# Class rows compared in 16 bits, token products over 128 partitions, and one matrix power moved ahead of the class count

## The chip, the core and the metric

The kernel runs on one core of a Trainium2 chip. The metric is device time in microseconds, from one launch to its end, as the median of several executions. PE is the matrix engine (TensorE), DVE the vector engine, ACT the scalar engine, POOL the GpSimd engine, SP the engine that issues most transfers.

## The reference

A small vision tower. 64 images of 96x96 become 64 tokens each of 64 features (a two-level Haar transform, resized to 8x8, seven maps times a weight `tok_W`), and a class token is put in front: 4160 nodes. Four state-space layers run over each image's tokens, then a graph attention over 262144 edges sends each node through experts.

```python
h = _L0_tok_ref(x, L0_tok_W, L0_tok_b)
h = jnp.concatenate([jnp.broadcast_to(cls_tok, ...), h], axis=1)
h = h + _L0_attn_ref(_layernorm(h), Win, ..., A, Bm, Cm, Dm)   # four state-space layers
h = h + _L0_ffn_ref(_layernorm(h), W_gat, ..., edge_index)      # graph attention and experts
# in _L0_ffn_ref: edges whose ends lie in the 4160 nodes count, others clip or drop
a = leaky_relu(a_src[src] + a_dst[dst]); ee = exp(a - segment_max(a, dst))
agg = segment_sum(h[src] * ee / denom[dst], dst)
```

Few edges have both ends among the nodes, so the kernel's first work is to find them and to sort them by destination.

## The kernel before

**Finding the edges (DVE).** The 262144 edges lie as 128 x 2048 keys. DVE takes the largest keys of each partition (`take_round`, `extract_dve`, lines 1065 to 1132) into `lkey_tab`. `classes_dve` (line 1134) then divides each key into a class, 0 to 127, which says which partition of the sorted list the edge belongs to, and the rest of the key. Classes are 32-bit numbers in `cls_tab`; places without a key get a class outside that range.

**Class rows and the class count.** For each of the first 160 columns (`RCOLS`) `classes_dve` spreads a class row: 128 places of 16 bits, one where the class stands. It does 16 columns (`BLK`) with one compare (`class_rows`, line 1168) of `cls_tab` and the 16-bit `iota_h`, in ten blocks, each with a step of the semaphore `ohs_ok`. The rows lie in `ohs`, one row after another. The wait on `tok_mm` ahead of them (line 1158) keeps them off the buffers of the token products. On PE `edges_pe` (line 746) adds up the rows with 160 products with the identity (line 754), each block behind its `ohs_ok`, and closes the sum (line 766, semaphore `cnt_ev`). `starts_dve` (line 1170) copies the counts out and works out where each class begins; POOL waits for the same `cnt_ev`.

**Tokens (PE, ACT, POOL).** Line 1945 maps image rows, line 1951 image columns, with 16 images to each of four products; ACT (line 1820) puts the result into `y2`, 32 partitions: 4 groups of 8 kinds of column. POOL's `spread_weights` (line 851) builds the weights `tokwd` from `tokw` and the pattern `pick`, a tile for each of the 4 groups. Line 1959 makes the tokens in four parts, each the sum of four products over 32 partitions: 16 products of 512 columns, which the trace counts as 32 records.

**Layer weights (PE, ACT).** `prep_weights` transposes the weights; `prep_powers` (line 828) squares the matrices `A` step by step, each step waiting for ACT's `kernel_step`; `prep_convolutions` (line 843) makes the convolutions of the layers, which `kernel_step(13)` (lines 878, 879) evacuates. PE's order is written out by hand: tokens, weights, powers 0 to 3, the class count with the work on the places behind it, powers 4 and 5, convolutions, then the layers. ACT's is: steps 0 to 12, the first norm's `root(1)` (squares on line 712, root on 714), step 13, then the layers.

**Layers and routing.** Beside four layers and two linear maps, the listed edges are routed to their places. DVE's `ranks_of` (line 1224) finds each column's place, 160 compares with a sum, 32 columns (`BIG`) in each of five stretches. POOL's `scale_rows` (lines 932 to 939) multiplies each class row by two parts of the key: line 935 into `lo_rows`, line 938 in place in `ohs`; 16 columns form a group, ten groups in all. ACT's `rank_steps_act` (line 614) makes the steps. PE's `route_group` (lines 790, 792) takes the scaled rows as weights; `ROUTED_AT` says which groups come after which linear map: none, 0, 1 and 2, 3 and 4, 5 and 6, 7 to 9. ACT's steps for a group wait for the group two before it to be routed.

**Last-edge count.** Later, in the expert stage, DVE makes 16-bit rows with a compare (lines 515, 517) in runs of four columns (`HRUN`), and PE multiplies them (line 568) with a step of four elements between columns.

**Gathers.** Behind the last norm POOL fetches source rows one column at a time (line 915), from about 311 us to 535 us; the scores and the output follow.

Of the kernel before, what the change touches and what calls it, by code (L numbers as in the profile page):

```python
# [15 lines left out]
F16 = mybir.dt.float16  # L16
# [85 lines left out]
def constants():  # L102
    eye = np.eye(P, dtype=np.float32)
    before = np.triu(np.ones((P, P), np.float32), 1)
    pick = np.zeros((32, 8), np.float32)
    pick[np.arange(32), np.arange(32) % 8] = 1
    wave = wavelet_operator()
    order = [8 * g + 4 * q + i for g in range(4) for i in range(4) for q in range(2)]
    step = np.zeros((THI, DHI), np.float32)
    step[np.arange(DHI) + 1, np.arange(DHI)] = 0.5  # L110
    step[np.arange(DHI), np.arange(DHI)] = -0.5
    return {"c_step": step, "c_eye": eye, "c_before": before, "c_pick": pick, "c_wave": wave,
            "c_waver": np.ascontiguousarray(wave[:, order])}


def tower(nc, x, cls_tok, tok_W, tok_b, Win, bin_, Wout, bout, A, Bm, Cm, Dm, W_gat, att_src, att_dst,
          b_gat, ln_gamma, ln_beta, W1, b1, W2, b2, edge_index, c_step, c_eye, c_before, c_pick, c_wave,
          c_waver, out):
    with ExitStack() as ctx:
# [44 lines left out]
        pick = sb("pick", [32, 8])  # L164
# [14 lines left out]
        y2 = early[0:32, IMAGES * (SIDE + 32):IMAGES * (SIDE + 64)].rearrange("p (m b) -> p m b", b=IMAGES)  # L179
# [5 lines left out]
        tokwd = prep_room(32, 4, 8, H)  # L185
# [7 lines left out]
        tokw = prep_room(32, 4, H)  # L193
# [60 lines left out]
        ohs = early[:, 0:RCOLS * P // 2].bitcast(F16).rearrange("p (j c) -> p j c", c=P)  # L254
# [234 lines left out]
        for m, (g, gc) in enumerate(MAPS):  # L489
            weight_dmas.append((tokw[gc * 8:gc * 8 + 8, g, :], rep(tok_W[m], 8)))  # L490
# [254 lines left out]

        def edges_pe(pe):
# [40 lines left out]
        def route_group(pe, hi_rows, lo_rows_, steps):  # L787

            for j in range(RBLK):
                pe.matmul(bank6[:, 0:CW + 1], hi_rows[:, j, :], steps[:, j, 0:CW + 1], start=False, stop=False,  # L790
# [5 lines left out]
        def route_pe(pe, g):  # L796

            pe.wait_ge(scaled_ok, g + 1)
            pe.wait_ge(pos_ok, g + 1)
            route_group(pe, ohs[:, g * RBLK:(g + 1) * RBLK, :], lo_rows[:, g % LO_RING], rank_steps[g % 2])  # L800

        def route_more_pe(pe):

            nbig = nc.tensor.value_load(ctl[0:1, 2:3], min_val=1, max_val=ECOL // BIG)
            with pe.If(nbig > R_BIG):
                with pe.Fori(R_BIG, nbig) as i:
                    for q in range(BIG // RBLK):
                        pe.wait_ge(scaled_ok, i * (BIG // RBLK) + (q + 1))
                        pe.wait_ge(pos_ok, i * (BIG // RBLK) + (q + 1))
                        route_group(pe, oh[:, q, :, :], lo_rows[:, q], rank_steps[q])  # L810
# [40 lines left out]
        def spread_weights(pool):  # L851
# [3 lines left out]
            for g in range(4):  # L855
                pool.tensor_tensor(tokwd[:, g, :, :], mid(tokw[:, g, :], 8), bc(pick[:, :], H), ALU.mult)
# [75 lines left out]
        def scale_rows(pool, hi_rows, lo_rows_, c):  # L932

            for j in range(RBLK):
                pool.tensor_scalar(lo_rows_[:, j, :], hi_rows[:, j, :], klo[:, c + j:c + j + 1], 0.0, ALU.mult, ALU.add)  # L935
            pool.drain()
            for j in range(RBLK):
                pool.tensor_scalar(hi_rows[:, j, :], hi_rows[:, j, :], khi[:, c + j:c + j + 1], 0.0, ALU.mult, ALU.add)  # L938
            pool.drain().then_inc(scaled_ok, 1)

        def first_rows_pool(pool, g):
# [6 lines left out]
            scale_rows(pool, ohs[:, g * RBLK:(g + 1) * RBLK, :], lo_rows[:, g % LO_RING], g * RBLK)  # L948

        def route_more_pool(pool):  # L950

            nbig = nc.gpsimd.value_load(ctl[0:1, 2:3], min_val=1, max_val=ECOL // BIG)
            with pool.If(nbig > R_BIG):
                with pool.Fori(R_BIG, nbig) as i:
                    await_then_pass(pool, more_ok, i - (R_BIG - 1), pool_passed)
                    key_parts(pool, rloc[:, BIG:2 * BIG], BIG)
                    for q in range(BIG // RBLK):
                        scale_rows(pool, oh[:, q, :, :], lo_rows[:, q], q * RBLK)
# [175 lines left out]
        def classes_dve(v, nwide, nbig):  # L1134

            v.wait_ge(pool_c, 1)
            with v.Fori(0, nwide) as i:
# [666 lines left out]
        def _(act):  # L1804
# [13 lines left out]
            for i in range(4):  # L1818
                act.wait_ge(x_cols, i + 1)
                act.activation(y2[:, :, 16 * i:16 * i + 16].rearrange("n m b -> n b m"),  # L1820
                               wide[0:32, i * 512:i * 512 + 512].rearrange("n (b m) -> n b m", m=32),
                               ACT.Copy).then_inc(x_cols_out, 1)
# [62 lines left out]
        def _(pool):  # L1885
            pool.memset(tokw[:, :, :], 0.0)
# [13 lines left out]
            pool.iota(iota_h[:, :], [[1, CW]], base=0, channel_multiplier=0, allow_small_or_imprecise_dtypes=True)  # L1900
            pool.iota(halves[:, :], [[1, CW + 1]], base=0, channel_multiplier=0, allow_small_or_imprecise_dtypes=True)
# [36 lines left out]
        def _(pe):  # L1938
# [11 lines left out]
            for i in range(4):  # L1950
                pe.matmul(wide[0:32, i * 512:i * 512 + 512], wave[:, :],  # L1951
                          y1[:, 16 * i:16 * i + 16, :], start=True, stop=True).then_inc(x_cols, 1)
# [215 lines left out]
```

## Time and profile before

| what | value |
|---|---|
| median of 3 runs | 603.62 us (603.37 to 604.2) |
| profiled execution | 602.39 us |
| its span | 600.6 us |
| busy, share of the span | DVE 83%, POOL 61%, PE 56%, ACT 41% |
| mean granted clock of PE | 0.667 |

Times in the trace count from the first instruction. The chain of waits is followed back from the last instruction to what released each step. A granted clock of 1.00 is 2.4 GHz, 0.50 is 1.2 GHz. The timeline merges like instructions that follow each other on an engine into one row, with their count.

### The profile page before, as it was taken

How to read it: one execution, taken by the hardware profiler on the slowest of the kernel's cores; microseconds unless marked ns; L12 is line 12 of the kernel's file. 1: busy time of each engine (PE TensorE's matmuls, PEld its weight loads, DVE VectorE, ACT ScalarE, POOL GpSimd, SP SyncE). 2: the span in 40 equal slices, each digit the busy share in tenths (PEclk: the TensorE clock that was granted, in tenths of full speed). 3: DMA queues.
4: the chain of work that ended last, by engine and by line, in shares of the span. 5: the costliest groups of instructions: out<-in, count | busy, mean ns of one | idle time of the engine just before them, and what ended most of it. 6: DMA issues, size and time to landing. Idle time of an engine off the chain costs nothing.

```text
span 600.6 us, 7985 instructions
## 1 busy us (share of the span) xinstructions
PE 333.5 (56%) x2188; PEld 259.8 (43%) x2188; DVE 498.9 (83%) x1577; ACT 244.7 (41%) x604; POOL 365.8 (61%) x551
## 2 busy tenths in 40 slices
PE   0577998864638393706789999977687300000000
PEld 0572348754537393706665565755465200000000
DVE  3997879799999999997777999999995389525886
ACT  0112011042676767556722225986894200000333
POOL 3080000499999999940027777777776778877720
PEclk9998555866959586957855555686696555555555
DMA  9600000030000000000334333222122383112111
GB/s 259 124 6 1 0 2 0 3 140 2 0 2 1 1 2 0 1 1 1 73 72 104 45 45 46 30 37 29 21 38 26 81 257 112 7 10 61 11 41 35
DMA packets 39146, 25.93 MB, mean 43 GB/s; under 512 B 33130, under 2 KB 37179, under 8 KB 37815
## 3 DMA queue, kind: packets, MB, share of 16 engines
q1 hardware_dynamic: 31047, 22.68, 14.0%
q0 software_dynamic: 6304, 2.43, 5.1%
q10 hardware_dynamic: 1744, 0.25, 0.3%
q8 instruction: 18, 0.29, 0.2%
q14 instruction: 33, 0.27, 0.1%
HBM read 13.99 MB, written 11.35 MB: 42 GB/s over the span
## 4 chain that ended last, share of the span: by engine, by line
POOL 33%; DVE 30%; issue 12%; PE 12%; DVEq 4%; ACT 4%; DMA 2%; POOLq 1%; ACTq 0%; SPq 0%
POOL late L915 28%; DVE oh L1224 10%; POOL key L998 5%; PE wide L1959 4%; DVE xc L890 3%; DVE s L887 2%; DVE key L1073 2%; DVE u L900 2%; PE bank L754 2%; DVE s L894 1%; DVE key L1069 1%; DMA late<-in_edge_index 1%; ACT sq L712 1%; PE wide L1951 1%; ACT key L614 1%
## 5 line engine op out<-in xcount | busy, mean ns | idle before, releaser
L915 POOL DMA_INDIRECT late<-node_tab,srci x164 | 169.0, 1030 | 101.7 <-issue 101.7
L938 POOL TENSOR_SCALAR spread_room<-spread_room,key 128x128 f16<-128x128 f16 x160 | 77.6, 504 | 1.6 <-issue 1.6
L649 PEld LDWEIGHTS wide<-w,oh 128*128 128x128 f32 x264 | 50.0, 282 | 45.2 <-issue 32.3
L935 POOL TENSOR_SCALAR late<-spread_room,key 128x128 f16<-128x128 f16 x160 | 66.1, 434 | 2.0 <-issue 2.0
L555 ACT ACTIVATE spread_room<-wlin,iota 128x160 bf16<-128x160 bf16 x198 | 64.7, 422 | 0.0
L721 PE MATMUL wide<-eye,u 128*128 128x128 f32 x112 | 23.6, 394 | 69.7 <-DVE u L900 61.7
L649 PE MATMUL wide<-w,oh 128*128 128x64 f32 x264 | 56.0, 379 | 6.4 <-ACT oh L688 6.4
L1224 DVE SCALAR_TENSOR_TENSOR oh<-iota,late 128x128 f16<-128x128 f32 x160 | 58.3, 428 | 0.0
L640 PE MATMUL wide<-uT,w 64*128 64x512 f32 (+1 forms) x72 | 55.8, 898 | 1.2 <-DVEq L2080 1.2
L721 PEld LDWEIGHTS wide<-eye,u 128*128 128x128 f32 x112 | 20.9, 211 | 71.8 <-DVE u L900 63.6
L921 POOL TENSOR_SCALAR key<-tabs 128x160 f32<-128x160 f32 x1 | 0.3, 323 | 68.0 <-PE bank L766 68.0
L688 ACT ACTIVATE oh<-wide,b1c 128x512 f32<-128x512 f32 (+1 forms) x36 | 23.2, 647 | 41.3 <-PE wide L640 41.3
L1577 DVE COPY_PREDICATED late<-tabs,bank 128x768 f32<-128x768 uint16 x33 | 33.7, 1022 | 2.5
L1945 PE MATMUL wide<-waver,spread_room 96*96 96x32 f32 x128 | 20.7, 348 | 21.2 <-DMA pick<-c_pick 21.2
L515 DVE TENSOR_SCALAR spread_room<-bank 128x192 bf16<-128x192 bf16 x192 | 31.9, 246 | 0.2
L1945 PEld LDWEIGHTS wide<-waver,spread_room 96*96 96x96 f32 x128 | 20.6, 280 | 21.2 <-DMA pick<-c_pick 21.2
L614 ACT ACTIVATE key<-halves,key 128x193 f16<-128x193 f16 x80 | 28.6, 443 | 0.6 <-PE bank L792 0.6
L614 ACT ACTIVATE spread_room<-halves,key 128x193 f16<-128x193 f16 x80 | 28.2, 450 | 0.0
L677 ACT ACTIVATE late<-late 128x512 f32<-128x512 f32 (+1 forms) x2 | 1.0, 523 | 66.3 <-DVEq L1597 66.3
L1959 PE MATMUL wide<-spread_room 32*128 32x512 f32 x32 | 26.3, 1014 | 1.1 <-ACT spread_room L1820 1.1
L737 PE MATMUL wide<-wlin,uT 128*128 128x128 f32 x192 | 26.3, 287 | 0.0
L658 ACT ACTIVATE uT<-wide 128x512 f32<-128x512 f32 x28 | 16.6, 597 | 23.7 <-PE wide L721 23.7
(355 smaller groups left out, 911.6 us busy)
## 6 DMA issues: line engine op xcount, KB each, us to landing
spread_room<-ye_tab SPq DMA_DIRECT2D x4, 1056.0 KB, 11.5
ye_tab<-oh SPq DMA_DIRECT2D x64, 64.0 KB
late<-node_tab,srci POOLq DMA_INDIRECT x164, 4.0
spread_room<-in_x SPq DMA_DIRECT2D x4, 576.0 KB, 10.4
late<-in_edge_index SPq DMA_DIRECT2D x2, 1024.0 KB, 6.5
tab_save<-tabs SPq DMA_DIRECT2D x1, 2048.0 KB, 6.3
scan_tab<-late SPq DMA_DIRECT2D x1, 1536.0 KB, 5.7
h<-h_tab SPq DMA_DIRECT2D x1, 1056.0 KB, 8.1
```

The lines of the kernel that those rows point to most:

```text
L555: m = act.activation(hl[:, d], codes, ACT.Sign, bias=iota[:, d:d + 1], scale=-1.0)
L614: m = act.activation(rank_steps[g % 2][:, j, 0:CW + 1], halves[:, :], ACT.Sign, bias=rloc[:, c:c + 1], scale=-1.0)
L640: pe.matmul(wide[:, (k % 2) * 512:(k % 2) * 512 + n], w1[lo:lo + 64, e, :], rhs, start=True, stop=True).then_inc(hid_mm, 1)
L649: last = pe.matmul(wide[:, (2 + b) * 512 + H * r4:(2 + b) * 512 + H * r4 + H], hidT[:, b, P * r4:P * r4 + P], w2[:, e, :], start=True, sto ...
L721: last = (pe.transpose(wide[:, 128 * i:128 * i + 128], u[:, 2 * i:2 * i + 2, :], eye[:, :]) if i < 16 else pe.transpose(wide[0:64, 2048:20 ...
L915: pool.indirect_dma_start(gath[:, l, :], None, node_tab, bass.IndirectOffsetOnAxis(ap=srci[:, l:l + 1], axis=0)).then_inc(signal, 16)
L935: pool.tensor_scalar(lo_rows_[:, j, :], hi_rows[:, j, :], klo[:, c + j:c + j + 1], 0.0, ALU.mult, ALU.add)
L938: pool.tensor_scalar(hi_rows[:, j, :], hi_rows[:, j, :], khi[:, c + j:c + j + 1], 0.0, ALU.mult, ALU.add)
L1224: v.scalar_tensor_tensor(unused[:, j, :], iota[:, 0:P], cls[:, j:j + 1], base[:, :], ALU.is_equal, ALU.mult, accum_out=ranks[:, j:j + 1])
L1577: v.copy_predicated(adst[:, :, :], mid(place_m[:, s, :].bitcast(U16), HEADS), bc(node_dst[:, s, :], CW))
L1945: last = pe.matmul(wide[0:SIDE, (i % 4) * 512 + 32 * k:(i % 4) * 512 + 32 * k + 32], xs[:, 4 * i + k, :], waver[:, :], start=True, stop=True)
L1959: last = pe.matmul(wide[:, i * 512:i * 512 + 512], lhs, tokwd[:, g, :, :], start=(g == 0), stop=(g == 3))
```

## The change

The token stage is laid over 128 partitions: the column products take all 64 images and 8 of 32 kinds of column each, ACT puts group g at partitions 32g to 32g + 31 of `y2`, `tokw`, `tokwd` and `pick` have 128 partitions, and four products of 128 partitions make the tokens. Five powers come ahead of the class count and one behind it. ACT's step 13 moves ahead of the first root.

`cls_h` holds the first 160 classes in 16 bits, clamped to -1 and 128, in a room (`cw`) that `classes_dve` has done with. `iota_run` holds each of 0 to 127 four times, in 16 bits. The rows of `ohs` are interleaved in runs of four columns: block, class, column in block. A compare still covers 16 columns. The count on PE, POOL's scaling and the routing read such a row with a step of four elements (`first_row`), and POOL writes the high rows so. Edges beyond the first 160 columns keep the old layout.

```diff
-        y2 = early[0:32, IMAGES * (SIDE + 32):IMAGES * (SIDE + 64)].rearrange("p (m b) -> p m b", b=IMAGES)
+        y2 = early[:, IMAGES * (SIDE + 32):IMAGES * (SIDE + 40)].rearrange("p (m b) -> p m b", b=IMAGES)
-        tokwd = prep_room(32, 4, 8, H)
+        tokwd = prep_room(P, 8, H)
...
         zeros = prep_room(P, 529)
-        tokw = prep_room(32, 4, H)
+        tokw = prep_room(P, H)
+        iota_run = prep_room(P, P * HRUN // 2).bitcast(F16).rearrange("p (c j) -> p c j", j=HRUN)
-        ohs = early[:, 0:RCOLS * P // 2].bitcast(F16).rearrange("p (j c) -> p j c", c=P)
+        ohs = early[:, 0:RCOLS * P // 2].bitcast(F16).rearrange("p (b c j) -> p b c j", c=P, j=HRUN)
+        cls_h = cw[:, 0, :].bitcast(F16)[:, 0:RCOLS]
+        def first_row(j):
+            return ohs[:, j // HRUN, :, j % HRUN]
-                    pe.matmul(bank6[:, 256:384], eye_h[:, :], ohs[:, j, :], start=(j == 0), stop=False,
+                    pe.matmul(bank6[:, 256:384], eye_h[:, :], first_row(j), start=(j == 0), stop=False,
-            route_group(pe, ohs[:, g * RBLK:(g + 1) * RBLK, :], lo_rows[:, g % LO_RING], rank_steps[g % 2])
+            route_group(pe, lambda j: first_row(g * RBLK + j), lo_rows[:, g % LO_RING], rank_steps[g % 2])
-            for g in range(4):
-                pool.tensor_tensor(tokwd[:, g, :, :], mid(tokw[:, g, :], 8), bc(pick[:, :], H), ALU.mult)
+            pool.tensor_tensor(tokwd[:, :, :], mid(tokw[:, :], 8), bc(pick[:, :], H), ALU.mult)
-            scale_rows(pool, ohs[:, g * RBLK:(g + 1) * RBLK, :], lo_rows[:, g % LO_RING], g * RBLK)
+            scale_rows(pool, lambda j: first_row(g * RBLK + j), lo_rows[:, g % LO_RING], g * RBLK)
+            v.tensor_scalar(cls_h, cls_tab[:, 0:RCOLS], -1.0, float(P), ALU.max, ALU.min)
+            v.drain()
             v.wait_ge(tok_mm, 4)
+            runs = BLK // HRUN
             for b in range(RCOLS // BLK):
-                class_rows(v, ohs[:, b * BLK:(b + 1) * BLK, :], cls_tab[:, b * BLK:(b + 1) * BLK]).then_inc(ohs_ok, 1)
+                cls = cls_h[:, b * BLK:(b + 1) * BLK].rearrange("p (b j) -> p b j", j=HRUN)
+                v.tensor_tensor(ohs[:, b * runs:(b + 1) * runs], cls.unsqueeze(2).broadcast_to([P, runs, P, HRUN]),
+                                iota_run[:, :, :].unsqueeze(1).broadcast_to([P, runs, P, HRUN]), ALU.is_equal)\
+                    .then_inc(ohs_ok, 1)
...
-            for n in range(PREP_STEPS - 1):
+            for n in range(PREP_STEPS):
                 kernel_step(act, n)
             root(act, 1)
-            kernel_step(act, PREP_STEPS - 1)
+            pool.iota(iota_run[:, :, :], [[1, P], [0, HRUN]], base=0, channel_multiplier=0,
+                      allow_small_or_imprecise_dtypes=True)
...
-                          y1[:, 16 * i:16 * i + 16, :], start=True, stop=True).then_inc(x_cols, 1)
+                          y1[:, :, 8 * g:8 * g + 8], start=True, stop=True).then_inc(x_cols, 1)
...
             for i in range(4):
-                for g in range(4):
-                    lhs = y2[:, 8 * g + 2 * i:8 * g + 2 * i + 2, :].rearrange("n q b -> n (q b)")
-                    last = pe.matmul(wide[:, i * 512:i * 512 + 512], lhs,
-                                     tokwd[:, g, :, :], start=(g == 0), stop=(g == 3))
-                last.then_inc(tok_mm, 1)
+                lhs = y2[:, 2 * i:2 * i + 2, :].rearrange("n q b -> n (q b)")
+                pe.matmul(wide[:, i * 512:i * 512 + 512], lhs, tokwd[:, :, :], start=True, stop=True)\
+                    .then_inc(tok_mm, 1)
             prep_weights(pe)
-            prep_powers(pe, 0, 4)
+            prep_powers(pe, 0, 5)
             edges_pe(pe)
-            prep_powers(pe, 4, 6)
+            prep_powers(pe, 5, 6)
             prep_convolutions(pe)
```

## Rows read from the trace of the kernel before

**Rows 1.** Chain of waits in order of time, 44 to 130 us: start, length, what.

```profile
55.39 26.29 PE wide L1959 x32
...
100.89 10.83 PE bank L754 x160
```

**Rows 2.** Timeline of DVE: start, length, engine, line, operation, tiles, idle before it.

```profile
83.02 0.29 DVE L1141 TENSOR_SCALAR late<-tabs 128x256 f32 x1 [1.41 <-issue]
...
83.39 0.29 DVE L1028 TENSOR_SCALAR late<-late 128x256 f32<-128x256 f32 x1
...
87.15 22.11 DVE L1168 TENSOR_TENSOR spread_room<-tabs,iota_h 128x2048 f16<-128x2048 f32 x10 [0.26 <-issue]
...
111.81 0.29 DVE L1173 COPY late<-bank 128x128 f32<-128x128 f32 x1 [2.56 <-PE bank L766]
```

**Rows 3.** Timeline of PE, powers, count and convolutions; same columns.

```profile
94.43 0.37 PE L834 MATMUL wide<-spread_room 64*64 64x4 f32 x2 [0.82 <-ACTq L880]
...
98.08 0.38 PE L834 MATMUL wide<-spread_room 64*64 64x8 f32 x2 [0.83 <-ACTq L880]
...
111.56 0.22 PE L766 MATMUL bank<-zero_h,eye_h 128*128 128x128 f16 x1
...
121.12 1.96 PE L847 MATMUL bank<-spread_room 64*128 64x64 f32 x8 [0.38 <-ACTq L880]
```

**Rows 4.** Windows of L754: stretch, length, PE busy, weight loads, granted clock, DMA.

```profile
100.83:104.20 3.37, 3.37 (x32) 3.37 (x33) 0.50 0.00 0
...
104.20:111.80 7.60, 7.52 (x131) 7.35 (x128) 0.97 0.02 4
```

**Rows 5.** Groups of DVE by shape: count, busy us, mean ns, idle before.

```profile
L515 DVE TENSOR_SCALAR spread_room<-bank 128x192 bf16<-128x192 bf16 x192 | 31.9, 246 | 0.2
...
L517 DVE TENSOR_SCALAR spread_room<-bank 128x96 bf16<-128x96 bf16 x3 | 0.6, 193 | 0.0
...
L1224 DVE SCALAR_TENSOR_TENSOR oh<-iota,late 128x128 f16<-128x128 f32 x160 | 58.3, 428 | 0.0
```

**Rows 6.** Windows of L568, the last-edge count; columns as in rows 4.

```profile
381.70:383.90 2.20, 2.20 (x36) 2.20 (x37) 0.50 0.38 52
...
385.00:387.50 2.50, 2.50 (x44) 2.50 (x42) 1.00 0.43 61
```

**Rows 7.** Groups of POOL by shape; columns as in rows 5.

```profile
L935 POOL TENSOR_SCALAR late<-spread_room,key 128x128 f16<-128x128 f16 x160 | 66.1, 434 | 2.0 <-issue 2.0
...
L1062 POOL TENSOR_SCALAR xc<-late 128x2048 f32<-128x2048 int32 x1 | 7.1, 7106 | 0.3 <-issue 0.3
...
L856 POOL TENSOR_TENSOR spread_room<-spread_room,pick 32x512 f32<-32x512 f32 x4 | 4.1, 1038 | 24.1 <-DMA b2r<-in_b 24.1
...
L921 POOL TENSOR_SCALAR key<-tabs 128x160 f32<-128x160 f32 x1 | 0.3, 323 | 68.0 <-PE bank L766 68.0
```

**Rows 8.** Timeline of DVE and POOL in the third layer, 177.4 to 179.2 us.

```profile
177.46 1.61 POOL L935 TENSOR_SCALAR late<-spread_room,key 128x128 f16<-128x128 f16 x4
...
177.72 0.36 DVE L1224 SCALAR_TENSOR_TENSOR oh<-iota,late 128x128 f16<-128x128 f32 x1
...
178.01 0.44 DVE L1224 SCALAR_TENSOR_TENSOR oh<-iota,late 128x128 f16<-128x128 f32 x1
...
178.39 0.45 DVE L1224 SCALAR_TENSOR_TENSOR oh<-iota,late 128x128 f16<-128x128 f32 x1
```

**Rows 9.** Timeline of POOL and PE, last scaled rows and their routing.

```profile
252.37 9.73 POOL L938 TENSOR_SCALAR spread_room<-spread_room,key 128x128 f16<-128x128 f16 x16 [0.16 <-issue]
...
291.88 0.24 PE L790 MATMUL bank<-key,spread_room 128*128 128x193 f16 x1 [3.21 <-ACT key L614]
```

**Rows 10.** Timeline of ACT, the first norm and the last rank steps.

```profile
123.88 2.31 ACT L712 ACTIVATE sq<-xc 128x1024 f32<-128x1024 f32 x2 [2.83 <-DVE xc L890]
...
286.08 5.66 ACT L614 ACTIVATE key<-halves,key 128x193 f16<-128x193 f16 x16 [0.60 <-PE bank L792]
```

More of the change, by code:

```diff
@@ L104, in constants @@
     before = np.triu(np.ones((P, P), np.float32), 1)
-    pick = np.zeros((32, 8), np.float32)
-    pick[np.arange(32), np.arange(32) % 8] = 1
+    pick = np.zeros((P, 8), np.float32)
+    pick[np.arange(P), np.arange(P) % 8] = 1
     wave = wavelet_operator()
@@ L163, in tower @@
         before = sb("before", [P, P])
-        pick = sb("pick", [32, 8])
+        pick = sb("pick", [P, 8])
         wave = sb("wave", [SIDE, 32])
@@ L489, in tower @@
         for m, (g, gc) in enumerate(MAPS):
-            weight_dmas.append((tokw[gc * 8:gc * 8 + 8, g, :], rep(tok_W[m], 8)))
+            weight_dmas.append((tokw[32 * g + gc * 8:32 * g + gc * 8 + 8, :], rep(tok_W[m], 8)))
         for i, w in enumerate([Win] + [Dm[l] for l in range(LAYERS)] + [Wout]):
@@ L785, in clear_chunk_pe, with route_group @@
                 pe.matmul(bank6[:, c:c + P], eye_h[:, :], zero_h[:, :], start=True, stop=False, skip_group_check=True)
-        def route_group(pe, hi_rows, lo_rows_, steps):
+        def route_group(pe, hi_row, lo_rows_, steps):
             for j in range(RBLK):
-                pe.matmul(bank6[:, 0:CW + 1], hi_rows[:, j, :], steps[:, j, 0:CW + 1], start=False, stop=False,
+                pe.matmul(bank6[:, 0:CW + 1], hi_row(j), steps[:, j, 0:CW + 1], start=False, stop=False,
                           skip_group_check=True)
@@ L809, in route_more_pe @@
                         pe.wait_ge(pos_ok, i * (BIG // RBLK) + (q + 1))
-                        route_group(pe, oh[:, q, :, :], lo_rows[:, q], rank_steps[q])
+                        route_group(pe, lambda j: oh[:, q, j, :], lo_rows[:, q], rank_steps[q])
             pe.matmul(bank6[:, 0:P], eye_h[:, :], zero_h[:, :], start=False, stop=True,
@@ L930, in key_parts, with scale_rows @@
             pool.drain()
-        def scale_rows(pool, hi_rows, lo_rows_, c):
+        def scale_rows(pool, hi_row, lo_rows_, c):
             for j in range(RBLK):
-                pool.tensor_scalar(lo_rows_[:, j, :], hi_rows[:, j, :], klo[:, c + j:c + j + 1], 0.0, ALU.mult, ALU.add)
+                pool.tensor_scalar(lo_rows_[:, j, :], hi_row(j), klo[:, c + j:c + j + 1], 0.0, ALU.mult, ALU.add)
             pool.drain()
             for j in range(RBLK):
-                pool.tensor_scalar(hi_rows[:, j, :], hi_rows[:, j, :], khi[:, c + j:c + j + 1], 0.0, ALU.mult, ALU.add)
+                pool.tensor_scalar(hi_row(j), hi_row(j), khi[:, c + j:c + j + 1], 0.0, ALU.mult, ALU.add)
             pool.drain().then_inc(scaled_ok, 1)
@@ L957, in route_more_pool @@
                     for q in range(BIG // RBLK):
-                        scale_rows(pool, oh[:, q, :, :], lo_rows[:, q], q * RBLK)
+                        scale_rows(pool, lambda j: oh[:, q, j, :], lo_rows[:, q], q * RBLK)
         def chunk_pool(pool, t, first=False):
@@ L1817, in _ @@
                                ACT.Copy).then_inc(x_rows_out, 1)
[L1818 to L1821, printed above, removed]
+            for g in range(4):
+                act.wait_ge(x_cols, g + 1)
+                act.activation(y2[32 * g:32 * g + 32, :, :].rearrange("n m b -> n b m"),
+                               wide[0:32, g * 512:g * 512 + 512].rearrange("n (b m) -> n b m", m=8),
                                ACT.Copy).then_inc(x_cols_out, 1)
-            for n in range(PREP_STEPS - 1):
+            for n in range(PREP_STEPS):
                 kernel_step(act, n)
             root(act, 1)
-            kernel_step(act, PREP_STEPS - 1)
             for r in range(LAYERS + 2):
@@ L1885, in _ @@
         def _(pool):
-            pool.memset(tokw[:, :, :], 0.0)
+            pool.memset(tokw[:, :], 0.0)
             pool.memset(win2[:, :, :], 0.0)
@@ L1949, in _ @@
             pe.wait_ge(x_rows_out, 16)
-            for i in range(4):
-                pe.matmul(wide[0:32, i * 512:i * 512 + 512], wave[:, :],
-                          y1[:, 16 * i:16 * i + 16, :], start=True, stop=True).then_inc(x_cols, 1)
+            for g in range(4):
+                pe.matmul(wide[0:32, g * 512:g * 512 + 512], wave[:, :],
+                          y1[:, :, 8 * g:8 * g + 8], start=True, stop=True).then_inc(x_cols, 1)
             pe.wait_ge(x_cols_out, 4)
```

## The prediction

> **What bounds the kernel now.** I read the chain of waits first, then each engine's timeline between 44 and 130 us, then the stage that follows, to see what hangs on the edited code. The execution that was profiled took 602.39 us, 600.6 of them span; the median of the runs is 603.62, or 1.23 above it. I make the sum against the profiled execution and take the difference off the median.
>
> The chain runs through the 16 token products and on through PE to the class count [rows 1]. The reader should not take the 26.3 us of those products for the price of the stage. Two engines race to the class count. DVE finishes picking keys, computes classes from 83.02 to 86.9, and spreads class rows from 87.15 in ten instructions, until about 109.3 [rows 2]. PE finishes the token products at 81.7, goes through weights and four powers, and starts counting at 100.9 [rows 1]; it ends at 111.78, 2.5 us behind DVE's last row, and DVE takes the count at 111.81 after 2.56 us idle [rows 2, 3]. So PE leads by 2.5 us, with DVE close behind: freeing PE alone gives little, halving the class rows alone gives nothing. Both together are worth what the pair of them is.
>
> From 111.81 on everything hangs on that copy: POOL, idle 68.0 us until the same count [rows 7], the places, the norms, the layers, the gathers. I found no transfer or clock later that keeps its own time, so I let the rest shift as a block.
>
> **The change part by part.**
>
> *Token products.* 32 records in 26.29 us are 0.82 each [rows 1], at the granted half clock for most of it. Four products leave eight records: 6.6 us, so PE is done with them near 62.0 in place of 81.7. Weights and four powers took 81.7 to 100.9, or 19.2, and now end near 81.2; the fifth power costs one step, 98.08 - 94.43 = 3.65 [rows 3], so PE is free at 84.8. The moving operand of the column products is now in runs of 8 words; were they twice as long (6 us more), PE would be free near 91, still ahead of most class rows. POOL's spread drops from four instructions of 1.04 to one, and there is one iota more; POOL waited 24.1 us for a transfer ahead of the first and 68.0 us for the count behind it [rows 7]. Both are hidden, and the larger pick table too, since PE's column products wait for DVE's bounds, not for the constants.
>
> *The clamp.* One instruction over 160 columns and its drain. A 256-column step of the same kind takes 83.39 - 83.02 = 0.37 [rows 2]; 160 columns make 0.32. Class rows start at 87.15 + 0.32 = 87.47.
>
> *Class rows.* Ten instructions of 2048 in 22.11 are 2.2 each [rows 2], one element per cycle with one operand in 32 bits. No two-operand compare in 16 bits is in the trace. The one bound is no gain: 2.2. The other comes from the compares of the last-edge count, 16 bits in runs of four as here: 192 columns took 246 ns and 96 took 193 [rows 5], 0.55 ns a column, two per cycle, though with one tensor operand. I take the nearer row, two per cycle: 1.07 + 0.07 = 1.14 each, 11.4 together. The last block ends at 98.9.
>
> *The count on PE.* It starts at the first block, 88.6. In the trace the count began at 0.50, 32 matmuls in 3.37 us, and ran at 0.97 afterwards, 0.056 each [rows 4]; what came before was small products. Started the same way, it has done some 32 by 92, when three to four blocks are there, and needs 0.9 per block from then on against DVE's 1.14. It catches up, and ends 16 x 0.056 = 0.9 behind the last block, plus the closing matmul and its latency, 0.3: 100.1. DVE copies at 100.15. The gain is 111.81 - 100.15 = 11.6.
>
> The count's moving operand now steps 8 bytes. The trace has such reads in the last-edge count: 65 weights and 64 moving columns, both stepped, at 0.062 us a pair, the same at granted 0.50 and at 1.00 [rows 6]. So something other than the array sets that pace. If it is the moving read, a column costs 0.97 ns, a count matmul 0.125, and the count ends at 88.6 + 20 + 0.3 = 108.9: gain 2.9. If it is the load of odd-sized weights, the step costs nothing. The contiguous 128-column row at 0.056 is nearest in size and weights, so I take that and keep 2.9 as an end. The Trainium skill (SBUF - State Buffer, section on the port swizzle) says that reads run at full rate while two accesses fall in one 16-byte line, which a step of 8 bytes just meets; by it the sum stays, by the row's upper end it loses 8.7.
>
> *The moved power and the moved step of ACT.* ACT now does the convolution's evacuation ahead of the first root. Behind the count PE went on from 111.78 to 123.08 with places, two powers and convolutions [rows 3]; 3.65 of that power has moved ahead, so the 7.7 left end at 107.8, and ACT's evacuation near 109. ACT's first Square, queued behind it, came at 123.88 after 2.83 us idle [rows 10], so it will be due near 112.2. Three us cover it; with that cover gone the wait would go straight onto the norm.
>
> *Routing.* The high rows are now stepped weights. By [rows 6] 128 of them cost at most 0.125 us, against 0.08 of moving columns that hide a load. One group of 16 in the last block is on the chain, since ACT's 16 steps wait for it [rows 10]: 0 to 0.7. I take 0.3.
>
> *POOL's scaling.* This is where the layout is paid for. POOL reads 320 times 128 columns at a step of 8 bytes now, and writes 160 so. The trace has no stepped POOL instruction. Below: 160 columns of 4 bytes take 323 ns and 128 of 2 bytes some 400 [rows 7, 8], so POOL's time goes by columns, not bytes, and a step may be free. Above: its slowest row per column is 7106 ns for 2048 [rows 7], 3.5 ns, which would add 0.3 us an instruction. I take nothing, by the row of 4-byte columns. The Trainium skill (GPSIMD Engine Reference, Performance pitfalls for Q7 kernels) puts a cliff at steps of more than 8 bytes, half again per element; 8 bytes is the last free one, so by it the sum stays too.
>
> Sum: 11.6 - 0.3 = 11.3; 602.39 becomes 591.1, the median 592.3.
>
> **The rivals.**
>
> *POOL's step costs (the other side).* DVE's 160 place compares share a port with POOL: the first ones follow at 0.29, the next at 0.38 while POOL's four take 1.61 [rows 8]. The two alternate, so a longer POOL instruction would lengthen DVE's compare by as much, on the chain. An undisturbed one takes 0.34 and a disturbed one 0.445, so the mean of 428 ns [rows 5] says that 0.84 of the 160 are such, 134. From 11.3/134 = 0.084 us an instruction on the gain is gone; at 0.1 the time is 605.7, at the upper bound 632. Against it: the pace by columns above. POOL's end has more room: its last group finishes at 262.1 and is routed at 291.9 [rows 9], 0.09 an instruction.
>
> *PE becomes the bound.* The stepped read, or a clock that stays at 0.50: 160 x 0.107 + 88.6 ends at 106.1, gain 5.7. Time 598 to 601. For it: the pace of [rows 6]; against it: dense 128-row work brought the clock up within this very count [rows 4].
>
> *The compare is between one and two per cycle.* A quarter of the way from 1.14 to 2.2, at 1.4 us a block, the last ends at 101.5 and the time is 594.9. For it: no row shows two 16-bit operands; against it: the rate of [rows 5] with one. The Trainium skill (Vector Engine (DVE) Microarchitecture Reference, section 5.2) has pairs of words that start on an odd word at 1.30 ns where aligned ones take 1.05; the new pattern tile starts on an odd word, behind 529 zeros, but is read as one run; by that page's ratio a block would be 1.4 us, an estimate, and no run here shows it.
>
> *The compare stays at one per cycle.* Then the change does little: rows end at 109.6, PE a block behind them, gain 0.1 to 0.9, time 602.7 to 603.5. Against it: the rate of 0.55 ns.
>
> **How the numbers follow.** Under 0.2% (1.2 us) a difference can't be told from none. Forecast 0.55; slower compare 0.06; PE bound 0.13; POOL's step 0.18, of which 0.09 still gains, 0.02 is level and 0.07 loses; one per cycle 0.05, level; something not seen 0.03, two thirds of it a loss. Faster 0.83 (0.55 + 0.06 + 0.13 + 0.09), same 0.08, slower 0.09. The forecast alone spans 590.8 to 593.5; up to 602.5 it takes in PE's bounds and the mild half of POOL's, and leaves out less than 2 in 10.
>
> **What would show it.** Right: ten compares near 1.14 us, DVE idle about 1.2 us ahead of the copy at about 100, POOL's scaling at means of 434 ns for the low rows as before, place compares at 428 ns. Wrong: compares near 2.2; count matmuls above 0.1 after the clock has risen; POOL's scaling longer, beside place compares that grow with it; ACT's first Square waiting for the convolution; a first norm that begins 11 us earlier while the gathers don't.

## The result, and the profile after

The changed kernel takes 599.75 us (median of ten runs, 598.43 to 602.38) against 603.61 for the kernel before: a ratio of 0.9945, 95% interval 0.9929 to 0.9961. It is faster, by 3.9 us where 11.3 were forecast. In a second series of twelve runs it took 600.16 against 602.47, 0.9955 [0.9932, 0.9979]. The profiled execution of the change is the longest of its ten, 602.38 us with a span of 600.6, while that of the kernel before (602.39) lies 1.2 us under its median; so the traces are read by stages, not by their ends.

First DVE's timeline from the clamp to the copy of the count (start, length, engine, line, operation, tiles, idle before it), which answers to [rows 2]:

```profile
86.77 0.24 DVE L1162 TENSOR_SCALAR late<-tabs 128x160 f16<-128x160 f32 x1 [0.26 <-issue]
87.09 11.44 DVE L1168 TENSOR_TENSOR spread_room<-late,spread_room 128x2048 f16<-128x2048 f16 x10
107.28 0.29 DVE L1183 COPY late<-bank 128x128 f32<-128x128 f32 x1 [8.75 <-PE bank L771]
```

The ten compares take 11.44 us in place of 22.11, 1.14 each. But DVE then sits idle for 8.75 us until PE closes the count, and the copy comes at 107.28, only 4.53 us ahead of 111.81. The chain of waits now has the count in it from its first matmul to its last (it answers to the last of [rows 1]):

```profile
88.46 18.72 PE bank L759 x160
```

That is 0.117 us a matmul. The windows of that line (stretch, length, PE busy, weight loads, granted clock, DMA) show whether the clock did it; they answer to [rows 4]:

```profile
88.40:92.00 3.60, 3.54 (x31) 3.57 (x32) 0.50 0.00 0
92.00:95.00 3.00, 3.00 (x28) 3.00 (x27) 0.58 0.02 5
95.00:99.00 4.00, 4.00 (x37) 3.99 (x35) 1.00 0.00 0
```

Counted by the weight loads, one for each matmul, a matmul takes 3.57/32 = 0.112 us at granted 0.50 and 3.99/35 = 0.114 at 1.00. The clock doubled and the pace did not move. In [rows 4] it went from 0.105 to 0.057 when the clock rose. The only thing that is new for PE is the moving operand, 128 columns at a step of 8 bytes: 0.117/128 is 0.91 ns a column.

PE's and ACT's timelines show the parts that were moved (the first row answers to the first of [rows 1], the fourth to the last of [rows 3], the row of ACT to the first of [rows 10]):

```profile
55.28 3.70 PE L1969 MATMUL wide<-spread_room 128*128 128x512 f32 x8 [1.11 <-ACT spread_room L1830]
...
80.24 0.42 PE L844 MATMUL bank<-spread_room 64*64 64x64 f32 x2
88.46 0.51 PE L759 MATMUL bank<-spread_room,eye_h 128*128 128x128 f16 x3 [7.80 <-DVE spread_room L1168]
...
112.98 1.96 PE L852 MATMUL bank<-spread_room 64*128 64x64 f32 x8 [0.38 <-ACTq L884]
```

```profile
119.75 1.06 ACT L714 ACTIVATE sq<-xc 128x1024 f32<-128x1024 f32 x1 [3.99 <-DVE xc L894]
```

The token products take 3.7 us in place of 26.3, PE is through five powers at 80.7 and waits 7.8 us for DVE's first rows. ACT's first Square waits for DVE's norm, not for the convolution ahead of it.

Last, the stage behind the count. Groups by shape of POOL and of DVE (count, busy us, mean ns, idle before) in the change, for the first of [rows 7] and the last of [rows 5]:

```profile
L942 POOL TENSOR_SCALAR spread_room<-spread_room,key 128x128 f16<-128x128 f16 x160 | 80.8, 659 | 1.6 <-issue 1.6
L939 POOL TENSOR_SCALAR late<-spread_room,key 128x128 f16<-128x128 f16 x160 | 69.4, 456 | 2.3 <-issue 2.3
```

```profile
L1234 DVE SCALAR_TENSOR_TENSOR oh<-iota,late 128x128 f16<-128x128 f32 x160 | 60.0, 439 | 0.0
...
L2067 DVE TENSOR_TENSOR u<-u,sq 128x1024 f32<-128x1024 f32 x4 | 5.6, 1410 | 0.5
L2067 DVE TENSOR_TENSOR u<-u,sq 128x1088 f32<-128x1088 f32 x4 | 5.5, 1370 | 0.0
```

The same adds of the layers, and POOL's high rows, in the kernel before:

```profile
L2058 DVE TENSOR_TENSOR u<-u,sq 128x1088 f32<-128x1088 f32 x4 | 5.1, 1278 | 0.0
L2058 DVE TENSOR_TENSOR u<-u,sq 128x1024 f32<-128x1024 f32 x4 | 5.0, 1256 | 0.5
```

```profile
L938 POOL TENSOR_SCALAR spread_room<-spread_room,key 128x128 f16<-128x128 f16 x160 | 77.6, 504 | 1.6 <-issue 1.6
```

POOL's stepped rows cost 3.3 us more for the low and 3.2 for the high ones, 20 ns an instruction. DVE beside it pays: the place compares take 60.0 in place of 58.3, the two-operand adds 11.1 in place of 10.1. That is 2.7 us on the path. DVE's whole busy time from the copy to POOL's first gather (stretch, length, DVE busy, granted clock, DMA), before and in the change, grows by as much, 2.8:

```profile
111.81:311.28 199.47, 180.43 (x526) 0.73 0.06 19
```

```profile
107.28:310.02 202.74, 183.19 (x526) 0.72 0.06 19
```

The timeline of both engines in the third layer answers to [rows 8]: compares at 0.45 and 0.46 beside POOL's instructions, 0.01 more than before, and one at 0.34 that starts at 177.20, in POOL's pause between 177.12 and its next instruction at 177.29.

```profile
173.94 3.18 POOL L939 TENSOR_SCALAR late<-spread_room,key 128x128 f16<-128x128 f16 x8
...
176.04 0.45 DVE L1234 SCALAR_TENSOR_TENSOR oh<-iota,late 128x128 f16<-128x128 f32 x1
...
176.81 0.46 DVE L1234 SCALAR_TENSOR_TENSOR oh<-iota,late 128x128 f16<-128x128 f32 x1
...
177.20 0.34 DVE L1234 SCALAR_TENSOR_TENSOR oh<-iota,late 128x128 f16<-128x128 f32 x1
```

### The profile page after: what moved, and what is told of

It is laid out like the page before. It is cut to its first block, busy times and chain, and to the rows that moved or that the text cites. A ratio compares the mean times of both kernels' runs of the same rounds, so it can differ in the third digit from the quotient of the medians.

```text
span 600.6 us, 7937 instructions
## 1 busy us (share of the span) xinstructions
PE 320.8 (53%) x2164; PEld 260.2 (43%) x2164; DVE 491.4 (82%) x1578; ACT 245.3 (41%) x604; POOL 371.8 (62%) x549
## 4 chain that ended last, share of the span: by engine, by line
DVE 34%; POOL 33%; issue 13%; DVEq 7%; PE 6%; ACT 3%; DMA 2%; POOLq 1%; SPq 0%; ACTq 0%
POOL late L919 28%; DVE oh L1234 10%; POOL key L1002 5%; PE bank L759 3%; DVE xc L894 2%; DVE s L891 2%; DVE key L1077 2%; DVE u L904 2%; DVE tabs L1130 2%; DVEq L1133 2%; DVE s L898 1%; DVE key L1073 1%; ACT sq L714 1%; DMA late<-in_edge_index 1%; DVE u L2067 1%
## 5 line engine op out<-in xcount | busy, mean ns | idle before, releaser
L942 POOL TENSOR_SCALAR spread_room<-spread_room,key 128x128 f16<-128x128 f16 x160 | 80.8, 659 | 1.6 <-issue 1.6
L939 POOL TENSOR_SCALAR late<-spread_room,key 128x128 f16<-128x128 f16 x160 | 69.4, 456 | 2.3 <-issue 2.3
L1234 DVE SCALAR_TENSOR_TENSOR oh<-iota,late 128x128 f16<-128x128 f32 x160 | 60.0, 439 | 0.0
L723 PEld LDWEIGHTS wide<-eye,u 128*128 128x128 f32 x112 | 21.3, 214 | 81.7 <-DVE u L904 73.7
L739 PEld LDWEIGHTS wide<-wlin,uT 128*128 128x128 f32 x192 | 24.2, 201 | 0.3
## 6 DMA issues: line engine op xcount, KB each, us to landing
spread_room<-ye_tab SPq DMA_DIRECT2D x4, 1056.0 KB, 11.4
```

The costliest lines, as they stand in the source:

```text
L723: last = (pe.transpose(wide[:, 128 * i:128 * i + 128], u[:, 2 * i:2 * i + 2, :], eye[:, :]) if i < 16 else pe.transpose(wide[0:64, 2048:20 ...
L739: return pe.matmul(wide[:, 128 * i:128 * i + 128], uT[:, i, :], wlin[:, w, :], start=True, stop=True)
L939: pool.tensor_scalar(lo_rows_[:, j, :], hi_row(j), klo[:, c + j:c + j + 1], 0.0, ALU.mult, ALU.add)
L942: pool.tensor_scalar(hi_row(j), hi_row(j), khi[:, c + j:c + j + 1], 0.0, ALU.mult, ALU.add)
L1234: v.scalar_tensor_tensor(unused[:, j, :], iota[:, 0:P], cls[:, j:j + 1], base[:, :], ALU.is_equal, ALU.mult, accum_out=ranks[:, j:j + 1])
```

## The experiments

The theory: the step of 8 bytes in the count's moving operand takes 7 of the forecast's 11.3 us, and POOL's step another 2 or 3 behind the count. The rivals: the count is slow for its clock or for what DVE does beside it; time is given back later in any case. Every kernel was timed against the kernel before; ratios stand with their 95% intervals.

**The count over contiguous columns.** Same rows, read as they lie: four columns' partial counts side by side, summed by DVE.

```diff
+        counts_ps = bank6[:, :].rearrange("p (c j) -> p c j", j=HRUN)
...
-                for j in range(b * BLK, (b + 1) * BLK):
-                    pe.matmul(bank6[:, 256:384], eye_h[:, :], first_row(j), start=(j == 0), stop=False,
+                for q in range(b * BLK // HRUN, (b + 1) * BLK // HRUN):
+                    pe.matmul(bank6[:, :], eye_h[:, :], ohs[:, q, :, :], start=(q == 0), stop=False,
...
-            v.tensor_copy(counts[:, :], bank6[:, 256:384])
+            v.reduce_sum(counts[:, :], counts_ps, axis=X)
```

Expected: 

> The change with its class rows read as they lie: the count is 40 matmuls of 512 contiguous columns in place of 160 of 128 columns at a step of 8 bytes, and DVE sums the four partial counts while it takes them out of PSUM. Compares, layout, POOL's scaling and routing stay as in the change. Theory 1 (the stepped moving operand paces the count at 0.90 ns a column whatever the clock): PE takes 0.43 us a matmul at granted 0.50 and 0.22 at 1.00, keeps up with DVE's 1.14 a block, and is done near 100 in place of 107.3; the sum over 512 columns takes 0.3 to 0.5 us longer than the copy of 128; the time falls by some 6.5 to 7 us from the change's, to about 593. Rival A (the count is slow for what DVE does beside it, or for the low clock): 512 columns take as long as four stepped matmuls, 0.46 us, the count ends at 107 again and the time is 600. Rival B (the gain at the count is given back later in any case, in the gathers): the count ends near 100, and the time is still 598 or more.

Measured: 592.18 us, 0.9834 [0.9801, 0.9868]. Its chain of waits, and the windows of its count:

```profile
88.42 10.31 DVE spread_room L1169 x9
98.78 1.04 PE bank L760 x4
99.91 0.69 DVE late L1184
```

```profile
88.50:92.00 3.50, 3.35 (x8) 1.20 (x9) 0.50 0.00 0
92.20:97.00 4.80, 4.80 (x24) 2.02 (x22) 1.00 0.00 0
```

The same 20480 columns, from the same memory and beside the same compares, now go at 0.42 us per 512 at the low clock and 0.22 (4.80/22) at the high one; four stepped matmuls took 0.47. DVE is the bound again, PE ends one block behind it, and the result is taken at 99.91. Clock and contention are out as causes of the slow count, and so is the rival that the gain is lost later in any case. The time is that of the forecast (592.3), but by luck in part: this kernel still pays POOL's step, its place compares taking 60.1 us.

**Runs of 2.** Only the width of the run changes, for layout, compare and pattern tile.

```diff
+CRUN = 2
...
-        ohs = early[:, 0:RCOLS * P // 2].bitcast(F16).rearrange("p (b c j) -> p b c j", c=P, j=HRUN)
+        ohs = early[:, 0:RCOLS * P // 2].bitcast(F16).rearrange("p (b c j) -> p b c j", c=P, j=CRUN)
...
-            return ohs[:, j // HRUN, :, j % HRUN]
+            return ohs[:, j // CRUN, :, j % CRUN]
```

Expected: 

> The change with runs of 2 columns in place of 4 in the class rows alone: the moving operand of the count, the high rows of the routing and POOL's scaling step 4 bytes in place of 8, and the compare runs over pairs. Theory 1 in the form that the pace goes by the step in bytes: a count matmul falls from 0.116 to about 0.06, DVE at 1.14 a block is the bound, the count ends near 100 and the time is 592 to 593; POOL's scaling stays between its times before and after. Theory 1 in the form that any step over one element costs the same: 0.116 again, 599 to 600. Rival (DVE's compare needs the run of 4 to go at two per cycle): compares at 2.2 us a block, the count ends near 110.5, the time is 602.5 to 604.

Measured: 589.60 us, 0.9783 [0.9751, 0.9814], the best of all kernels here, some 10 us below the change. DVE's timeline, the windows of the count, and the groups of POOL and DVE:

```profile
87.18 11.44 DVE L1169 TENSOR_TENSOR spread_room<-late,spread_room 128x2048 f16<-128x2048 f16 x10
99.86 0.29 DVE L1184 COPY late<-bank 128x128 f32<-128x128 f32 x1 [1.25 <-PE bank L772]
```

```profile
88.50:91.50 3.00, 2.95 (x29) 2.98 (x30) 0.50 0.00 0
91.70:98.00 6.30, 6.26 (x108) 6.04 (x106) 1.00 0.01 3
```

```profile
L943 POOL TENSOR_SCALAR spread_room<-spread_room,key 128x128 f16<-128x128 f16 x160 | 78.5, 542 | 1.6 <-issue 1.6
L940 POOL TENSOR_SCALAR late<-spread_room,key 128x128 f16<-128x128 f16 x160 | 66.1, 436 | 2.3 <-issue 2.3
```

```profile
L1235 DVE SCALAR_TENSOR_TENSOR oh<-iota,late 128x128 f16<-128x128 f32 x160 | 58.4, 429 | 0.0
```

At a step of 4 bytes a count matmul takes 0.10 at the low clock and 0.058 at the high one, as good as contiguous; POOL and the place compares are back at their old times within 1 us and 0.1 us. A pair is enough for the fast compare. So the price is one of the width of the step, not of stepping. Against the wide count, whose result is taken at the same time, the median is 2.6 us lower; 0.4 of that is the longer sum over 512 columns, and the rest fits the 2.7 that POOL's step of 8 bytes costs behind the count, within the intervals.

**Layout without the fast compare, and neither of the two.** One kernel keeps the classes in 32 bits in the new layout; the other has the token products, powers and ACT's order alone.

```diff
-            v.tensor_scalar(cls_h, cls_tab[:, 0:RCOLS], -1.0, float(P), ALU.max, ALU.min)
-            v.drain()
...
-                cls = cls_h[:, b * BLK:(b + 1) * BLK].rearrange("p (b j) -> p b j", j=HRUN)
+                cls = cls_tab[:, b * BLK:(b + 1) * BLK].rearrange("p (b j) -> p b j", j=HRUN)
```

Expected: 

> The change with its layout and all else, but with the classes left in 32 bits and no clamp: only the 16-bit compare is undone. Compares go at 2.2 us a block, the last ends near 109, and PE, 1.86 us behind it for 16 stepped matmuls, ends near 111: DVE's copy comes about 0.7 us ahead of that of the kernel before. What is left against the kernel before is what the layout costs behind the count. Theory that POOL's stepped rows and the compares beside them cost 1.7 us or more: 604 to 605, slower than before by 0 to 0.2 per cent. Rival (the layout costs nothing behind the count): 602.5 to 603.2, faster than before by 0.1 per cent or so.

```diff
-        ohs = early[:, 0:RCOLS * P // 2].bitcast(F16).rearrange("p (b c j) -> p b c j", c=P, j=HRUN)
+        ohs = early[:, 0:RCOLS * P // 2].bitcast(F16).rearrange("p (j c) -> p j c", c=P)
...
+                class_rows(v, ohs[:, b * BLK:(b + 1) * BLK, :], cls_tab[:, b * BLK:(b + 1) * BLK]).then_inc(ohs_ok, 1)
```

Expected: 

> Only the token products, the five powers ahead of the count and ACT's order; class rows, compare, count and scaling as in the kernel before. PE is free near 83 and follows DVE: compares end near 109, the count 1 us behind, DVE's copy near 110.2 in place of 111.81. Theory (the order of powers is harmless and everything shifts): 1.2 to 1.6 us off the kernel before, 602.0 to 602.4. Rival (ACT's moved step or the power cost on the chain later what they save): 603.6 or more. Its difference to the kernel with classes in 32 bits, whose compares are as long, is the price of the layout: 2 us or more if POOL's stepped rows cost, 0.8 if only the last 16 stepped matmuls do.

Measured: 605.63 us, 1.0039 [1.0018, 1.0061], slower than before; and 601.19, 0.9969 [0.9946, 0.9992], faster. The copy of the count in the one with the layout, and its groups of DVE:

```profile
111.21 0.29 DVE L1181 COPY late<-bank 128x128 f32<-128x128 f32 x1 [2.17 <-PE bank L771]
```

```profile
L1232 DVE SCALAR_TENSOR_TENSOR oh<-iota,late 128x128 f16<-128x128 f32 x160 | 60.3, 441 | 0.0
...
L2065 DVE TENSOR_TENSOR u<-u,sq 128x1024 f32<-128x1024 f32 x4 | 5.7, 1422 | 0.5
L2065 DVE TENSOR_TENSOR u<-u,sq 128x1088 f32<-128x1088 f32 x4 | 5.6, 1396 | 0.0
```

and in the one without:

```profile
110.44 0.29 DVE L1177 COPY late<-bank 128x128 f32<-128x128 f32 x1 [1.22 <-PE bank L771]
```

```profile
L1228 DVE SCALAR_TENSOR_TENSOR oh<-iota,late 128x128 f16<-128x128 f32 x160 | 58.3, 429 | 0.0
...
L2061 DVE TENSOR_TENSOR u<-u,sq 128x1088 f32<-128x1088 f32 x4 | 5.1, 1278 | 0.0
L2061 DVE TENSOR_TENSOR u<-u,sq 128x1024 f32<-128x1024 f32 x4 | 5.1, 1270 | 0.5
```

The medians are 4.4 us apart. The traces account for 0.8 at the copy, 2.0 in the place compares and 1.1 in the adds, 3.9 in all. The layout of 4, without the fast compare, costs these 4.4 us, more than the 2.4 that token products, powers and ACT's order earn by themselves. Those gain 1.4 us at the copy and 2.4 in the median, so no cost of the moved power shows.

**The fast compare without runs.** The change's 16-bit classes, broadcast at step 0 against contiguous rows.

```diff
-                v.tensor_tensor(ohs[:, b * runs:(b + 1) * runs], cls.unsqueeze(2).broadcast_to([P, runs, P, HRUN]),
-                                iota_run[:, :, :].unsqueeze(1).broadcast_to([P, runs, P, HRUN]), ALU.is_equal)\
-                    .then_inc(ohs_ok, 1)
+                class_rows(v, ohs[:, b * BLK:(b + 1) * BLK, :], cls_h[:, b * BLK:(b + 1) * BLK]).then_inc(ohs_ok, 1)
```

Expected: 

> The change with its 16-bit classes, but the class rows laid out as in the kernel before, one column behind the other: the class is broadcast along the innermost axis (step 0) against the row of iota, both in 16 bits. Theory 2 (two per cycle needs both operands to move by packed pairs, so the run of 4 was what bought the fast compare): 2.2 us a block as with 32-bit classes, DVE's copy near 110.6, 601 to 602, as with the token products alone. Rival (16 bits alone buy it): 1.14 us a block, count of contiguous rows at 0.056 to 0.107 each, copy near 99.9, POOL's scaling and the place compares at the times of the kernel before: 588 to 589.5, no slower than runs of 2.

Measured: 600.96 us, 0.9983 [0.9960, 1.0006]. Its group of class compares:

```profile
L1174 DVE TENSOR_TENSOR spread_room<-late,iota_h 128x2048 f16<-128x2048 f16 x10 | 22.1, 2283 | 0.1
```

All operands are 16 bits wide and the compare is as slow as with 32. Runs alone don't buy the rate either: with runs of four and classes in 32 bits, in the experiment above, the ten compares took 22.1 us too. It takes both, 16 bits and a run in which the innermost step is one. The Trainium skill (VectorE: DVE Perf Modes, "What auto-detection actually checks") asks for every tensor in 16 bits at a step of one for the doubled rate; the pair of runs, 1.14 and 2.2 us, agrees.

**Runs of 8.** As with 2, the constant at 8.

```diff
+CRUN = 8
```

Expected: 

> The change with runs of 8 columns in the class rows: the count's moving operand, the high rows and POOL's scaling step 16 bytes. Count matmuls so far: 56 ns contiguous and 58 ns at a step of 4 bytes at granted 1.00, 116 ns at a step of 8 bytes at either clock. Theory 1a (the moving read goes by the bytes that it steps over, 8 bytes in 0.9 ns): 0.23 us a matmul, 37 us in all, DVE's copy near 126 and the time near 620. Theory 1b (it goes by accesses, two bytes at a time once the step is above 4): 0.116 again, copy near 107.3 and the time 600 to 603. Theory 4 (POOL's stepped rows cost behind the count: 66.1 and 77.6 us for low and high rows in ten groups at steps of 2 bytes, 66.1 and 78.5 at 4, 69.4 and 80.8 at 8): longer again, 72 to 76 and 84 to 88, and the place compares, 58.3 us in ten stretches at 2 and 4 bytes and 60.0 at 8, at 61.5 to 64; from the copy to the end another 2 to 6 us more than in the change. Rival to it (8 bytes is already the slow kind and a wider step adds nothing): scaling and place compares as in the change.

Measured: 660.62 us, 1.0982 [1.0951, 1.1013], 40 us later than theory 1a, the slower of the two, had it. The windows of the count, and the groups of POOL and of DVE:

```profile
95.00:125.00 30.00, 30.00 (x134) 16.24 (x131) 0.50 0.00 1
```

```profile
L943 POOL TENSOR_SCALAR spread_room<-spread_room,key 128x128 f16<-128x128 f16 x160 | 110.9, 1052 | 1.6 <-issue 1.6
L940 POOL TENSOR_SCALAR late<-spread_room,key 128x128 f16<-128x128 f16 x160 | 89.8, 586 | 2.3 <-issue 2.3
```

```profile
L1235 DVE SCALAR_TENSOR_TENSOR oh<-iota,late 128x128 f16<-128x128 f32 x160 | 73.7, 524 | 0.0
...
L1229 DVE TENSOR_SCALAR late<-tabs 128x32 f32<-128x32 f32 x5 | 16.3, 3256 | 0.4
...
L1241 DVE TENSOR_SCALAR jrow<-jrow 128x32 f32<-128x32 f32 x5 | 10.7, 2139 | 0.0
```

The count matmul takes 0.23 us (30.00/131), twice that of 8 bytes, as the theory by bytes had it; here the granted clock stayed at 0.50, so what it would be at 1.00 is open. The copy comes at 125.3. What no theory had is the size of the second price. POOL's rows take 201 us in place of 150, and the place compares 73.7. And DVE's instructions over 32 columns with one operand, which take 0.24 and 0.17 us on average in the change, take 3.3 and 2.1. The timelines of DVE and POOL show what they wait for, and where they don't:

```profile
146.36 2.51 DVE L1229 TENSOR_SCALAR late<-tabs 128x32 f32<-128x32 f32 x1
...
169.36 0.42 DVE L1229 TENSOR_SCALAR late<-tabs 128x32 f32<-128x32 f32 x1
```

```profile
135.97 12.87 POOL L943 TENSOR_SCALAR spread_room<-spread_room,key 128x128 f16<-128x128 f16 x16 [0.17 <-issue]
...
166.92 7.80 POOL L940 TENSOR_SCALAR late<-spread_room,key 128x128 f16<-128x128 f16 x16 [0.20 <-issue]
```

The first ends at 148.87, POOL's batch of 16 high rows at 148.84: DVE's instruction gets through when the whole batch is over, not between two of its instructions. Eight of the ten instructions of these two lines start beside a batch of high rows, and all eight end within 0.05 us of the batch's end. The other two start beside low rows, which POOL reads in steps but writes contiguously, and take 0.42 and 0.17. In the kernel before, the change and the kernel with runs of 2, all ten start beside low rows, so whether a batch of high rows at a narrower step would hold them up as long is not shown.

Against the change the place compares add 13.7 us, these two lines some 25 (27.0 less 2.0), the copy 18.0; together 57 of the 60.9 us between the medians. So the prediction's rival of POOL's step is real, with the place and the coupling that it named and a second one beside it; at 8 bytes it is mild, at 16 it loses more than the change earns.

**POOL by runs.** On top of runs of 2, POOL scales a whole run in one product of 256 contiguous elements.

```diff
+            n = RBLK // CRUN
+            runs = ohs[:, g * n:(g + 1) * n]
+            lo = lo_runs[:, g % LO_RING]
+            for out, k in ((lo, klo), (runs, khi)):
+                for b in range(n):
+                    c = g * RBLK + b * CRUN
+                    pool.tensor_tensor(out[:, b], runs[:, b], mid(k[:, c:c + CRUN], P), ALU.mult)
+                last = pool.drain()
...
-            scale_rows(pool, lambda j: first_row(g * RBLK + j), lo_rows[:, g % LO_RING], g * RBLK)
+            scale_runs(pool, g)
```

Expected: 

> The kernel with runs of 2, with POOL's scaling as it would follow from the layout: one product over 256 contiguous elements of a run in place of two over 128 stepped ones, the factors broadcast, the low rows laid out in runs too. Theory (POOL's instructions hold DVE's two-operand instructions up one for one, so half as many POOL instructions free DVE): place compares below 58.4 us in ten stretches, 54 to 57, and 2 to 4 us off 589.6. Rival (what counts is POOL's time by element and by read, and two tensor operands read more): POOL's product at 0.6 to 0.9 us a run, place compares longer than 58.4, and the time 590 or more.

Measured: 611.78 us, 1.0146 [1.0115, 1.0177]: slower than before, against the theory of this run. POOL's groups, and the place compares:

```profile
L956 POOL TENSOR_TENSOR spread_room<-spread_room,key 128x256 f16<-128x256 f16 x80 | 55.8, 732 | 1.4
L956 POOL TENSOR_TENSOR late<-spread_room,key 128x256 f16<-128x256 f16 x80 | 53.5, 703 | 23.4 <-PE bank L799 21.7 <-issue 1.5
```

```profile
L1249 DVE SCALAR_TENSOR_TENSOR oh<-iota,late 128x128 f16<-128x128 f32 x160 | 71.7, 513 | 0.0
```

POOL was busy for 109 us in place of 145 and held DVE up more, not less: 13.3 us on the place compares. From the copy to the first gather DVE is busy for 202.3 us, where it is 180.2 with runs of 2; that is the 22.2 between the two medians. Half as many instructions of POOL, each with two tensor operands, disturb DVE more than the full number with one.

**The change once more.**

Expected: 

> The changed kernel once more, to see what the ledger of the traces leaves open. Theory (all of the missing gain is the count's stepped read and what POOL's stepped rows cost behind the count): against the kernel before the copy comes 4.5 us earlier, the place compares cost 1.7, the two-operand adds of the layers 1.0 and the reductions of places 0.2 more, so 1.6 us or 0.27 per cent are left, about 601.5 to 602. Rival (something else gives time back in the last 290 us, from the first gather on): 599 to 600 again, as in the first ten runs, and a profile whose stretch from the first gather to the end is shorter than the 289.3 us of the kernel before.

Measured: 600.16 us, 0.9955 [0.9932, 0.9979]. Copy at 107.57, POOL's groups at 69.3 and 80.8 us, the trace as in the first profile. The ledger of 1.6 us lies inside this interval (1.3 to 4.1) and below that of the first ten runs (2.4 to 4.3); the median lies between the two expectations, nearer to the rival's. The stretch that the rival asked for is 288.9 us against 289.3, too small a difference to tell.

## Why the prediction was wrong

The failing step is in the count on PE: "The contiguous 128-column row at 0.056 is nearest in size and weights, so I take that". It took 0.117, and the copy came at 107.28 in place of 100.15: 7.1 of the 11.3 us. The other end of that sentence, 0.97 ns a column from [rows 6], was nearly the answer (0.91). Those rows had the same step and also showed the sign to go by: a pace that is equal at granted 0.50 and 1.00. The nearest row was to be chosen by what sets the pace, and the forecast chose by size. The rival "PE becomes the bound" had the place right, with 0.13. That its time (598 to 601) holds the result is partly luck: 592.3 and 7.1 make 599.4, but POOL's price comes on top of that, and a gain that no trace explains makes up for it.

The Trainium skill (SBUF - State Buffer, section on the port swizzle) asks for two accesses in a 16-byte line for the full rate, which a step of 8 bytes still gives. For PE's moving operand the runs show 0.056 contiguous, 0.058 at 4 bytes and 0.117 at 8; the measurement decides.

The second step that missed is POOL's scaling, taken at nothing: 20 ns an instruction, which comes out as 2.7 us on DVE. The rival's rule, as much on each of 134 disturbed compares, gives 2.7 as well, but only by chance: the compares grew by 1.7, and the adds, which it did not count, by 1.0. Its upper bound of 0.3 us an instruction does not follow from its row either: 128 columns at 3.5 ns are 0.45 us, 0.05 above the 0.40 that an instruction already took. The Trainium skill (GPSIMD Engine Reference, Performance pitfalls for Q7 kernels) puts the cliff beyond 8 bytes; the traces agree on the cliff (144 us of POOL's rows before, 150 at 8 bytes, 201 at 16), while the step of 8 costs 6.5 us. The Trainium skill (GPSIMD Engine Reference, Key points) also has POOL contend with DVE's instructions of two inputs in SBUF; the adds that grew by a tenth bear it out.

What held: the clamp and the compares (11.4 forecast, 11.44; the odd start of the pattern tile costs nothing), the first block at 88.5, token products hidden (their own time was over-estimated, 3.7 against 6.6, without effect), PE free early, ACT's step ahead of the root covered. The 0.3 for stepped weights did not show: the same 17 records of the routing group behind the last linear map are busy 2.78 us before and 2.79 after, while their weight loads grow from 1.63 to 1.93 under the moving columns.

So of 11.3: 4.53 at the copy (0.38 of it are starts of DVE's pick that differ between executions), less 2.7, leaves 1.8, or some 2 us under the first median's 3.9. That rest is open, and the traces don't hold it: at the first gather the change is 1.3 us ahead of the kernel before in one profile (310.02 against 311.28) and 0.7 behind in the other (311.96). The stretch from the first gather to the end takes 289.3 us in the profiled execution before, 290.6 and 288.9 in the two of the change, 286.2 with 16-bit classes without runs and 290.5 with 32-bit classes: it varies by 4 us among kernels that are alike there, and no run here says what sets it.

## What to carry to other kernels

A layout that speeds up its writer is to be priced at every reader, by rows with the same step; a row that keeps one pace at both clock levels, as that of the last-edge count did, is a hint that the read sets it, and here that pace went with the layout. Take the narrowest run that gets the writer's fast rate: here a pair gave all of it, 589.6 us against 599.8. POOL's longer instructions reached the path through DVE's two-operand ones: an engine beside the path has its price there.

## What the runs showed of the hardware

PE's moving operand of 128 columns in 16 bits: 0.056 us contiguous, 0.058 at a step of 4 bytes (both at granted 1.00), 0.117 at 8 bytes at either level, 0.23 at 16 bytes at granted 0.50. In the one profile at 16 bytes the granted clock stayed at 0.50 through the whole count, in which PE was recorded busy for 36.2 of 36.4 us; at 8 bytes it had risen to 1.00 by 95 us. What held it is not shown.

POOL's multiply by one factor per partition, 160 high rows and 160 low: 144 us at 2 bytes, 145 at 4, 150 at 8, 201 at 16. At 16 bytes DVE's short one-operand instructions took up to 4.85 us where they started beside a batch of high rows, ending with the batch, and 0.17 and 0.42 beside low rows; in the kernel before (2 bytes), the kernel with runs of 2 (4 bytes) and the change (8 bytes) they never met high rows and took 0.2 on average. As a product of two tensors POOL needs 109 us for the same elements, and DVE's compares beside it go from 58.4 to 71.7 us.
